# Four PSUM banks for scores and two for maxima in the second half of an attention

## The chip, the cores and the metric

One core of one Trainium2 chip. The metric is device time in microseconds (us) of one execution of the whole program, the median of the runs. Times within a program come from one profiled execution and its trace.

## The reference, cut to what matters

A "macaron" block on 2048 rows of 256: a feed-forward layer (FFN), an attention, the same FFN again, each behind a layer norm and added to its input.

```python
x = x + 0.5 * ffn(layernorm(x), ...)     # 256 -> 2048 -> 256, 4-bit weights
x = x + attn(layernorm(x), ...)          # 16 heads of 16, causal, S = 2048
x = x + 0.5 * ffn(layernorm(x), ...)

# attn
scores = einsum('bqhd,bkhd->bhqk', q, k) / sqrt(16)
scores = where(causal, scores, min)
o = einsum('bhqk,bkhd->bqhd', softmax(scores), v) @ Wo.T + bo
```

## The kernel before, in words

The kernel writes out by hand the order of every engine's work, and engines wait for each other on semaphores. The attention is cut into groups of 4 heads by 512 queries (a quarter of the rows, `qt` 0 to 3), 16 groups in all. The first 8 groups (`qt` 0 and 1) are the first half, the other 8 the second; each half is followed by the second FFN on its rows. A step `d` is one group and one block `kb` of 128 keys: 48 steps (0 to 47) in the first half, 112 (48 to 159) in the second, where a group has 12 or 16.

In a step TensorE computes, for each head `j` of the four, the scores of 128 keys against up to 512 queries (`score`, matmul L875: four matmuls of 32 output rows that run side by side, one PSUM bank in all). ScalarE takes the exponential of each bank into the ring `prob` in SBUF (L1364, one bank each; from step `TAILS[h]` on L1369, two banks each). On the diagonal POOL zeroes what the mask hides (L693). One step later TensorE multiplies `prob` with V into bank 6 (`weigh`, L964: fp32, four heads side by side).

The exponential needs each query's maximum. This kernel computes it ahead of time, by scores of its own: `maxima(n)` on TensorE (L903, 128 queries by up to 512 keys, one bank), read by VectorE (L1578 a reduction over 512 columns; L1581 with the mask on the diagonal over 128 to 512 columns, ended by a short read of the accumulator). The maxima are turned (L914) and stored next to the queries, so that the score matmul subtracts them. There are 640 maxima. 319 are done in the first half and beside the FFNs; the last 321 (`LATE` on) are spread over steps 48 to 137 by `late_quota` and `max_steps`, three or four a step. `maxima_behind(d, j)` says behind which score they stand: with four, one behind each score, with three, one behind each of the scores 1, 2 and 3. Behind the four scores of a step follows `weigh(d - 1)`. Steps 138 to 159 have no maxima left (`TAILS[1]` = 138).

TensorE thus runs, in program order: score, maximum, score, maximum, score, maximum, score, maximum, product with V. Eight PSUM banks are shared out by `score_bank` and `max_bank`: maxima cycle through banks 0 to 2 (`MBANKS` = 3), scores through 3 to 5 (`SBANKS` = 3), bank 6 holds the output (`O0`), bank 7 the turns (`X0`). From step 138 on the scores have banks 2 to 5 (`TAIL_BANKS` = 4). A score waits until the exponential has read the score before it in the same bank (`scores_before`, in `score`), a maximum until VectorE has read the one `MBANKS` before it (`max_read`, in `maxima`):

```python
if scores_before(n):
    pe.wait_ge(s["exp"], scores_before(n)[-1] + 1)
...
if bridge + MBANKS <= n < N_HALF or n >= LATE + MBANKS:
    pe.wait_ge(s["max_read"], n - MBANKS + 1)
```

Of the kernel before, what the change touches and what calls it, by code (L numbers as in the profile page):

```python
# [46 lines left out]
MBANKS = 3  # L47
# [5 lines left out]
def build_program(nc, h, Wq, bq, Wk, bk, Wv, bv, Wo, bo, gW, gS, uW, uS, dW, dS, out):  # L53
# [6 lines left out]
    with outer:  # L60
# [67 lines left out]
        def program(s, t):  # L128
# [36 lines left out]
            SPLIT = begin[NG_H]  # L165
# [7 lines left out]
            def key_load(g, c):  # L173

                return loads.index((g // NG_H, groups[g][1], c))

            def key_slot(r):
                return (0, 1, 2, 3, 4, 5, 0, 2, 1, 3, 4, 0, 5, 2, 7, 6, 1, 3, 4, 0, 5, 2, 7, 1)[r]

            def loads_before(r):  # L180
                return [e for e in range(r) if key_slot(e) == key_slot(r)]
# [20 lines left out]
            N_HALF = NHQ * len(chunks)  # L202
# [42 lines left out]
            LATE = N_HALF + N_MID  # L245
# [95 lines left out]
            S0, M0, O0, X0 = 3, 0, 6, 7  # L341
# [3 lines left out]
            TAIL_BANKS = 4  # L345

            def half_of(d):
                return int(d >= SPLIT)

            def score_bank(n):  # L350
                h = half_of(n // 4)
                if n < 4 * TAILS[h]:
                    return S0 + (n - 4 * HALVES[h][0]) % SBANKS
                return 2 + (n - 4 * TAILS[h]) % TAIL_BANKS

            def scores_before(n):

                return [e for e in range(4 * HALVES[half_of(n // 4)][0], n) if score_bank(e) == score_bank(n)]

            def max_bank(n):  # L360
                if n < N_EARLY:
                    return 4 + early_place["max", n] % 2
                if n < N_EARLY + N_BRIDGE:
                    return (2, X0)[(n - N_EARLY) % 2]
                if N_HALF <= n < LATE:
                    return 4 + mid_place["max", n] % 2
                return M0 + n % MBANKS

            def turn_bank(g):
                if turn_at[g] == -2:  # L370
# [11 lines left out]
            with ExitStack() as st:  # L382
# [78 lines left out]
                def queries(g):  # L461

                    return (q_early if g % QSLOTS < 2 else q_more)[:, g % 2]

                def keys(r):

                    slot = key_slot(r)
                    return (k_early, k_more, k_late, k_last)[slot // 2][:, slot % 2]
# [4 lines left out]
                with nc.Block() as block:  # L473
# [249 lines left out]
                    def _(pe):  # L723
# [127 lines left out]
                        def score(d, j):  # L851
                            g, kb = steps[d]
                            at = first_query(groups[g][0], kb)
                            n = 4 * d + j
                            h = half_of(d)
                            if kb == 0 and j == 0:
                                pe.wait_ge(s[f"max_in{g % 4}"], 16 * (g // 4 + 1))
                                if g == 0:
                                    pe.wait_ge(s["ones"], 64)
                                if g == 4:  # L860
                                    pe.wait_ge(s["ones"], 96)
                                if g == NG_H + 2:
                                    pe.wait_ge(s["ones"], 128)
                            if n == 4 * TAILS[h]:
                                pe.wait_ge(s["max_read"], (N_HALF, NHQ * len(chunks))[h])
                            if scores_before(n):
                                pe.wait_ge(s["exp"], scores_before(n)[-1] + 1)
                            elif h and n == 4 * SPLIT:
                                pe.wait_ge(t["product"], 2 * NQ)
                                pe.wait_ge(s["max_read"], LATE)  # L870
                                pe.wait_ge(s["x_free"], max(turn_use[g] for g in MID_TURNS.values()) + 1)
                            part = slice(0, KR + NPART)
                            c, o = divmod(kb, SUB)
                            for r in range(0, P, 32):
                                last = nc.tensor.matmul(psum[r:r + 32, score_bank(n), at:BT], keys(key_load(g, c))[part, j, o * P + r:o * P + r + 32],  # L875
                                                        queries(g)[part, j, at:BT], start=True, stop=True, skip_group_check=True)
                            last.then_inc(s["scored"], 1)

                        def maxima(n):
                            e, hd = divmod(n, NHQ)  # L880
                            g, i, c = chunks[e]
                            qt, r = groups[g][0], key_load(g, c)
                            if i == 0 and hd == 0:
                                pe.wait_ge(s[f"q_in{g % QSLOTS}"], 16 * (g // QSLOTS + 1))
                                pe.wait_ge(s[f"kv_in{key_slot(r)}"], 48 * (len(loads_before(r)) + 1))
                            bridge = N_EARLY + N_BRIDGE
                            if bridge + MBANKS <= n < N_HALF or n >= LATE + MBANKS:
                                pe.wait_ge(s["max_read"], n - MBANKS + 1)
                            elif bridge <= n < N_HALF:
                                pe.wait_ge(s["max_read"], bridge)  # L890
                                pe.wait_ge(s["full"], NU * NB)
                                pe.wait_ge(s["v"], SUB * NB)
                            elif N_EARLY + 2 <= n < bridge:
                                pe.wait_ge(s["max_read"], n - 1)
                            elif n == N_EARLY + 1:
                                pe.wait_ge(s["x_free"], turn_use[EARLY - 1] + 1)
                            cols = BT if c < qt else P * (i + 1)
                            if n < N_EARLY or N_HALF <= n < LATE:
                                nc.tensor.matmul(psum[:, max_bank(n), 0:cols], queries(g)[0:KR, hd, i * P:(i + 1) * P],  # L899
                                                 keys(r)[0:KR, hd, 0:cols], start=True, stop=True).then_inc(s["max_scored"], 1)  # L900
                            else:
                                for k in range(0, P, 32):
                                    last = nc.tensor.matmul(psum[k:k + 32, max_bank(n), 0:cols], queries(g)[0:KR, hd, i * P + k:i * P + k + 32],  # L903
                                                            keys(r)[0:KR, hd, 0:cols], start=True, stop=True, skip_group_check=True)
                                last.then_inc(s["max_scored"], 1)
# [12 lines left out]
                        def slot_step(work, u):  # L918

                            kind, n = work[u]  # L920
                            if u >= 2:
                                kind_2, n_2 = work[u - 2]
                                if kind_2 == "max":
                                    pe.wait_ge(s["max_read"], n_2 + 1)
                                else:
                                    pe.wait_ge(s["x_free"], turn_use[n_2] + 1)
                            if kind == "max":
                                maxima(n)
                            else:
                                turn_max(n)  # L930
# [142 lines left out]
                        for b in range(NB):  # L1073
                            pe.wait_ge(s["xt_lo"], F_USE[b] + 1)
                            for q in range(NQ):
                                n = JOB_OF.get(q) if b == 0 else None
# [800 lines left out]
```

## Time and profile before

| | |
|---|---|
| runs | 1048.62, 1049.1, 1050.09 us; median 1049.1 |
| profiled execution | 1049.06 us, of which the span from first to last instruction is 1047.3 |
| busy share of the span | TensorE 97%, VectorE 66%, ScalarE 53%, POOL 9% |
| mean granted clock of TensorE | 0.996 |
| attention, second half, steps with maxima | about 637 to 857 us |

Shares over the whole span mix the FFNs, where TensorE works alone for long, with the attention, where three engines are busy. The stretch that matters is read by itself. In the rows, PE is TensorE's matmuls, PEld its weight loads (which run ahead, beside earlier matmuls), DVE is VectorE, ACT ScalarE, POOL GpSimd. "[0.30 <-PE psum L903]" is idle time of the engine before the row and what ended it.

### The profile page before, as it was taken

How to read it: one execution, taken by the hardware profiler on the slowest of the kernel's cores; microseconds unless marked ns; L12 is line 12 of the kernel's file. 1: busy time of each engine (PE TensorE's matmuls, PEld its weight loads, DVE VectorE, ACT ScalarE, POOL GpSimd, SP SyncE). 2: the span in 40 equal slices, each digit the busy share in tenths (PEclk: the TensorE clock that was granted, in tenths of full speed). 3: DMA queues.
4: the chain of work that ended last, by engine and by line, in shares of the span. 5: the costliest groups of instructions: out<-in, count | busy, mean ns of one | idle time of the engine just before them, and what ended most of it. 6: DMA issues, size and time to landing. Idle time of an engine off the chain costs nothing.

```text
span 1047.3 us, 23461 instructions
## 1 busy us (share of the span) xinstructions
PE 1012.5 (97%) x9550; PEld 701.3 (67%) x9550; DVE 696.3 (66%) x1605; ACT 553.2 (53%) x1008; POOL 98.4 (9%) x337
## 2 busy tenths in 40 slices
PE   7999999999999799989999999999999989999998
PEld 5888888887887444348877774444444334588887
DVE  7986545657647688756778877889889852443333
ACT  6754442442343677762422226787887877633332
POOL 0000000000000336320000000121021111100000
PEclk9999999999999999999999999999999999999999
DMA  7000043043031363130000002121210100000000
GB/s 209 1 23 14 1 138 75 2 136 77 1 81 62 96 163 85 53 76 18 1 1 21 1 1 63 38 47 34 58 39 2 23 3 2 1 1 1 21 1 21
DMA packets 85283, 44.20 MB, mean 42 GB/s; under 512 B 48056, under 2 KB 85176, under 8 KB 85176
## 3 DMA queue, kind: packets, MB, share of 16 engines
q1 hardware_dynamic: 85176, 42.71, 15.7%
q8 instruction: 75, 1.23, 0.5%
q14 instruction: 32, 0.26, 0.1%
HBM read 25.63 MB, written 16.78 MB: 40 GB/s over the span
## 4 chain that ended last, share of the span: by engine, by line
PE 86%; DVE 8%; ACT 3%; issue 2%; DMA 1%; POOL 0%; SPq 0%; ACTq 0%; POOLq 0%; DVEq 0%
PE psum L1034 17%; PE psum L779 16%; PE psum L875 10%; PE psum L964 9%; PE psum L794 8%; PE psum L1053 8%; PE psum L903 7%; PE psum L899 3%; DVE attn_part_max L1578 3%; PE psum L826 2%; ACT attn_prob L1369 2%; PE psum L1009 1%; PE psum L838 1%; PE psum L123 1%; PE psum L976 1%
## 5 line engine op out<-in xcount | busy, mean ns | idle before, releaser
L1364 ACT ACTIVATE attn_prob<-psum 128x512 f32<-128x512 f32 (+3 forms) x508 | 236.4, 544 | 70.2 <-PE psum L875 68.4
L1578 DVE TENSOR_REDUCE attn_part_max<-psum 128x1 f32<-128x512 f32 x384 | 241.8, 684 | 31.6 <-PE psum L899 16.9
L779 PE MATMUL psum<-ffn_xt,all_w_hi 128*128 128x512 f32 x512 | 165.9, 405 | 0.0
L964 PE MATMUL psum<-attn_prob,attn_vals 128*32 128x512 f32 (+3 forms) x1280 | 145.9, 530 | 4.1 <-POOL attn_prob L693 3.6
L1581 DVE CUSTOM_DVE_ANT_0 attn_junk<-psum,attn_mask 128x128 bf16<-128x128 f32 (+3 forms) x256 | 116.0, 489 | 42.3 <-PE psum L903 25.7
L1405 ACT ACTIVATE ffn_act_out<-psum 128x512 f32<-128x512 f32 x64 | 38.3, 599 | 142.7 <-PE psum L1034 142.0
L1053 PE MATMUL psum<-all_w_hi,ffn_inner 128*128 128x256 f32 x512 | 103.3, 287 | 0.2
L779 PEld LDWEIGHTS psum<-ffn_xt,all_w_hi 128*128 128x128 f32 x512 | 91.8, 190 | 16.7
L779 PE MATMUL psum<-ffn_xt,all_w_lo 128*128 128x512 f32 x256 | 101.3, 396 | 0.0
L794 PE MATMUL psum<-all_w_hi,ffn_inner 128*128 128x256 f32 x512 | 100.5, 281 | 0.4 <-DVE all_x L1529 0.2
L693 POOL TENSOR_SCALAR_AFFINE_SELECT attn_prob<-attn_prob 128x128 f32<-128x128 f32 x256 | 72.7, 299 | 263.1 <-ACT attn_prob L1364 202.2
L1242 ACT ACTIVATE ffn_act_out<-psum 128x512 f32<-128x512 f32 x64 | 38.2, 597 | 98.1 <-PE psum L779 97.9
L1517 DVE TENSOR_TENSOR ffn_inner<-ffn_act_out,ffn_inner 128x512 fp32r<-128x512 f32 x64 | 44.1, 689 | 63.6 <-ACT ffn_inner L1248 63.3
L1034 PE MATMUL psum<-ffn_xt_odd,all_w_hi 128*128 128x512 f32 x256 | 85.2, 414 | 0.0
L794 PEld LDWEIGHTS psum<-all_w_hi,ffn_inner 128*128 128x128 f32 x512 | 82.5, 188 | 3.3 <-issue 1.1
L1053 PEld LDWEIGHTS psum<-all_w_hi,ffn_inner 128*128 128x128 f32 x512 | 82.9, 189 | 2.1 <-DVE ffn_inner L1680 0.6
L1034 PE MATMUL psum<-ffn_xt_even,all_w_hi 128*128 128x512 f32 x256 | 83.5, 407 | 0.2 <-DVE ffn_xt_even L1675 0.2
L1685 DVE TENSOR_TENSOR ffn_act_out<-ffn_act_out,psum 128x512 f32<-128x512 f32 x64 | 43.8, 685 | 58.8 <-ACT ffn_act_out L1405 58.5
L1411 ACT ACTIVATE ffn_inner<-ffn_act_out 128x512 fp32r<-128x512 f32 x64 | 40.4, 631 | 63.4 <-PE psum L1053 53.4
L1053 PE MATMUL psum<-all_w_lo,ffn_inner 128*128 128x256 f32 x256 | 71.4, 279 | 0.0
L794 PE MATMUL psum<-all_w_lo,ffn_inner 128*128 128x256 f32 x256 | 71.2, 278 | 0.0
L1369 ACT ACTIVATE attn_prob<-psum 128x1024 f32<-128x1024 f32 (+3 forms) x66 | 53.6, 868 | 22.3 <-PE psum L875 21.9
(168 smaller groups left out, 1646.7 us busy)
## 6 DMA issues: line engine op xcount, KB each, us to landing
qk_rows<-qkv_parts SPq DMA_DIRECT2D x16, 384.0 KB, 2.6
qk_rows<-qkv_parts SPq DMA_DIRECT2D x16, 256.0 KB, 2.9
attn_q_early<-qk_rows SPq DMA_DIRECT2D x8, 384.0 KB, 3.6
attn_k_early<-qk_rows SPq DMA_DIRECT2D x8, 384.0 KB, 4.1
attn_vals<-v_rows SPq DMA_DIRECT2D x48, 64.0 KB, 3.7
attn_q_more<-qk_rows SPq DMA_DIRECT2D x8, 384.0 KB, 3.5
attn_k_more<-qk_rows SPq DMA_DIRECT2D x7, 384.0 KB, 4.5
attn_k_late<-qk_rows SPq DMA_DIRECT2D x6, 384.0 KB, 3.5
```

Of the source, the lines that this page charges most:

```text
L693: nc.gpsimd.affine_select(out=tile, in_=tile, compare_op=ALU.is_ge, fill=0.0, base=0, pattern=[[1, P]], channel_multiplier=-1).then_inc(s[ ...
L779: last = nc.tensor.matmul(psum[:, 2 * m + q % 2, :], w_part[a][:, 3 * g + m, pl, o:o + P], xt[:, b % 2, c, pl, :], start=(n == 0), stop=(n ...
L794: last = nc.tensor.matmul(psum[:, ACC + i // 2, (i % 2) * H:(i % 2 + 1) * H], inner[:, a, q % 2, i * P:(i + 1) * P], w_part[e][:, 3 * (c / ...
L875: last = nc.tensor.matmul(psum[r:r + 32, score_bank(n), at:BT], keys(key_load(g, c))[part, j, o * P + r:o * P + r + 32], queries(g)[part, ...
L903: last = nc.tensor.matmul(psum[k:k + 32, max_bank(n), 0:cols], queries(g)[0:KR, hd, i * P + k:i * P + k + 32], keys(r)[0:KR, hd, 0:cols], ...
L964: last = nc.tensor.matmul(psum[32 * hd:32 * hd + 32, O0, at:BT], vals[:, key_slot(r) * SUB + kb % SUB, VALUES_AT[hd]:VALUES_AT[hd] + 32], ...
L1034: last = nc.tensor.matmul(psum[:, 2 * m + q % 2, :], w_part[a][:, 3 * g + m, pl, o:o + P], xt2[b % 2][:, c, pl, :], start=(n == 0), stop=( ...
L1053: last = nc.tensor.matmul(psum[:, ACC + i // 2, (i % 2) * H:(i % 2 + 1) * H], inner2[:, a, q % 2, i * P:(i + 1) * P], w_part[e][:, 3 * (c ...
L1364: nc.scalar.activation(prob[:, n % PRING, at:BT], psum[:, score_bank(n), at:BT], ACT.Exp).then_inc(s["exp"], 1)
L1369: nc.scalar.activation(prob[:, n % PRING:n % PRING + 2, at:BT], psum[:, bank:bank + 2, at:BT], ACT.Exp).then_inc(s["exp"], 2)
L1578: nc.vector.tensor_reduce(to, psum[:, bank, :], AX.X, ALU.max).then_inc(s["max_read"], 1)
L1581: nc.vector.tensor_tensor_reduce(out=junk[:, hd % 2, 0:cols], in0=psum[:, bank, 0:cols], in1=mask[:, BT - cols:BT], scale=1.0, scalar=STAR ...
```

## The change

In the second half of the attention scores cycle through four banks (2 to 5) from its first step, and maxima through two (0 and 1). A maximum waits for the read of the one two before it, a score for the exponential of the one four before it. The first half, the maxima beside the FFNs and steps 138 to 159 keep their banks. The line that chooses between one-bank and two-bank exponentials (L1362) is as before.

```diff
             def score_bank(n):
                 h = half_of(n // 4)
+                if h:
+                    return 2 + (n - 4 * SPLIT) % TAIL_BANKS
                 if n < 4 * TAILS[h]:
                     return S0 + (n - 4 * HALVES[h][0]) % SBANKS
                 return 2 + (n - 4 * TAILS[h]) % TAIL_BANKS
...
-                return M0 + n % MBANKS
+                return M0 + n % (MBANKS if n < N_HALF else 2)
...
-                            if bridge + MBANKS <= n < N_HALF or n >= LATE + MBANKS:
+                            if bridge + MBANKS <= n < N_HALF:
                                 pe.wait_ge(s["max_read"], n - MBANKS + 1)
+                            elif n >= LATE + 2:
+                                pe.wait_ge(s["max_read"], n - 1)
```

## Rows read from the trace of the kernel before

**Rows 1.** Busy time by engine, steps 48 to 137 and the stretch behind them.

```profile
core 0: us, PE busy (x) PEld busy (x) DVE busy (x) ACT busy (x) POOL busy (x), PEclk, DMA share, GB/s
637.20:857.00 219.80, 215.74 (x3468) 90.83 (x3472) 186.38 (x440) 175.38 (x373) 31.75 (x118) 1.00 0.13 31
...
857.00:905.85 48.85, 43.67 (x575) 17.75 (x567) 12.24 (x34) 37.69 (x46) 8.87 (x35) 1.00 0.01 2
```

**Rows 2.** The chain of waits, 637.2 to 857, shares by line.

```profile
by line: PE psum L875 32.4%; PE psum L964 29.7%; PE psum L903 27.2%; DVE attn_part_max L1578 3.7%; ACT attn_prob L1364 2.3%; PE psum L976 1.6%; issue 1.2%; DMA attn_q_more<-attn_max_rows 1.0%; DVE attn_junk L1581 0.4%; ACT attn_prob L1369 0
```

**Rows 3.** The chain in order of time (start, us, what), two steps.

```profile
652.65 0.86 PE psum L964 x8
653.52 0.22 PE psum L875 x4
653.73 0.22 PE psum L903 x4
...
655.04 0.22 PE psum L903 x4
655.26 0.86 PE psum L964 x8
...
657.87 0.86 PE psum L964 x8
```

**Rows 4.** Timeline (start, us): four exponentials; maxima and their reads.

```profile
653.84 2.07 ACT L1364 ACTIVATE attn_prob<-psum 128x512 f32<-128x512 f32 x4 [0.39 <-PE psum L875]
...
794.17 0.39 PE L903 MATMUL psum<-attn_k_more,attn_q_more 96*32 96x512 bf16 x4
...
794.62 7.37 DVE L1578 TENSOR_REDUCE attn_part_max<-psum 128x1 f32<-128x512 f32 x12 [0.30 <-PE psum L903]
...
795.36 0.10 PEld L903 LDWEIGHTS psum<-attn_k_more,attn_q_more 96*32 96x32 bf16 x4 [0.26 <-DVE attn_part_max L1578]
795.36 0.40 PE L903 MATMUL psum<-attn_k_more,attn_q_more 96*32 96x512 bf16 x4
...
799.05 0.10 PEld L903 LDWEIGHTS psum<-attn_k_more,attn_q_more 96*32 96x32 bf16 x4 [0.34 <-DVE attn_part_max L1578]
```

**Rows 5.** Who waited for whom, 637.2 to 857: us in total, times, longest.

```profile
PEld psum L875 <- ACT attn_prob L1364: 48.2, 157, 1.7
...
PEld psum L903 <- DVE attn_part_max L1578: 17.9, 64, 0.5
...
PEld psum L903 <- DVE attn_part_max L1581: 4.3, 14, 0.4
```

**Rows 6.** Groups by form, 637 to 857: busy us, mean ns | idle before.

```profile
L903 PE MATMUL psum<-attn_k_more,attn_q_more 96*32 96x512 bf16 x252 | 24.2, 381 | 0.0
...
L1581 DVE CUSTOM_DVE_ANT_0 attn_junk<-psum,attn_mask 128x128 bf16<-128x128 f32 x24 | 6.7, 289 | 3.8 <-PE psum L903 3.7
...
L903 PE MATMUL psum<-attn_k_last,attn_q_more 96*32 96x256 bf16 x48 | 3.4, 273 | 0.0
```

**Rows 7.** Timeline of VectorE: two reads of 256 columns on the diagonal.

```profile
695.33 0.42 DVE L1581 CUSTOM_DVE_ANT_0 attn_junk<-psum,attn_mask 128x256 bf16<-128x256 f32 x1
695.67 0.08 DVE L1581 DVE_READ_ACCUMULATOR2_ANT attn_part_max<- 128x1 f32 x1
695.67 0.42 DVE L1581 CUSTOM_DVE_ANT_0 attn_junk<-psum,attn_mask 128x256 bf16<-128x256 f32 x1
```

**Rows 8.** Timeline of TensorE behind step 138: pauses before scores and products.

```profile
861.30 0.62 PE L875 MATMUL psum<-attn_q_more,attn_k_last 99*32 99x512 bf16 x8 [0.41 <-ACT attn_prob L1369]
...
863.83 1.06 PE L964 MATMUL psum<-attn_prob,attn_vals 128*32 128x512 f32 x8 [0.19 <-POOL attn_prob L693]
...
865.50 0.85 PE L964 MATMUL psum<-attn_prob,attn_vals 128*32 128x384 f32 x8 [0.17 <-POOL attn_prob L693]
```

## The prediction, made blind

> **What bounds the kernel now.** I read the stretch that the change touches first, by engine: steps 48 to 137, the 90 steps of the second half in which maxima are still being computed, take 219.8 us. TensorE is busy 215.74 of them at a granted clock of 1.00 (2.4 GHz), VectorE 186.38, ScalarE 175.38 [rows 1]. A busy TensorE says little while matmuls overlap, so I go on to the chain of waits: 32.4 + 29.7 + 27.2 = 89.3% of the stretch is scores (L875), products with V (L964) and maxima (L903) one after the other; VectorE's reads of maxima (L1578) hold 3.7%, ScalarE's exponentials (L1364) 2.3% [rows 2]. In order of time a step is eight pieces of 0.22 us, score and maximum in turn, and one of 0.86, the product with V; the products start at 652.65, 655.26 and 657.87, so 2.61 us a step and nothing between [rows 3]. A step with three maxima has one piece less: 2.39. VectorE needs four reads at a pitch of 7.37/12 = 0.614, so 2.46, and ScalarE 2.07 for four exponentials [rows 4]: both fit below TensorE, VectorE with 0.15 to spare. TensorE's stream is the bound, and it runs in program order: whatever it waits for before one maximum delays every score and product behind it.
>
> The waits seem to say otherwise: TensorE's weight loads waited 48.2 us for exponentials before scores (157 times), and 17.9 + 4.3 us for VectorE before maxima [rows 5]. But these are waits of weight loads, which run ahead; the matmuls before them are still streaming (the chain has no hole there), so nearly all of it is hidden. What is not hidden is at most the 219.8 - 215.74 = 4.1 us in which TensorE is idle.
>
> **The change, part by part.** *Scores on four banks.* Score n now waits for exponential n-4 instead of n-3. It adds no instruction. Exponentials were already one bank each in these steps, so that part of its description moves nothing; steps 138 to 159 keep their four banks and their two-bank exponentials. The gain lies between 0 and all of ScalarE's share of the chain, 2.3% of 219.8 = 5.1 us.
>
> *Maxima on two banks.* Maximum n now waits until VectorE has read n-2, not n-3. The third maximum of a step needs the bank of the first, and behind the waiting maximum stand the next score, the last maximum and the product; ScalarE waits for those scores, VectorE for that maximum. The durations:
> - From a maximum's matmul to its read: 794.17 to 794.62, so 0.45 [rows 4].
> - From the start of a read to the next matmul in its bank: the read that started at 794.62 lets the load and matmul of three maxima later go at 795.36, so 0.74; the seventh read starts at 794.62 + 6 x 0.614 = 798.30 and frees the maximum at 799.05, 0.75 [rows 4]. I take 0.75. It cannot be below the read's pitch, 0.614; above it I allow one weight load more, 0.10 [rows 4], which makes 0.85.
>
> A step with four maxima, from its first score at 0: first maximum at 0.22, read at 0.67, so its bank is free at 0.67 + 0.75 = 1.42, while TensorE would be at the third maximum at 1.09: a pause of 0.33. The second read starts at 0.67 + 0.61 = 1.28 and frees its bank at 2.03, while TensorE, already late, comes to the fourth maximum at 1.42 + 0.44 = 1.86: 0.17 more. The product follows at 2.25 and ends at 3.11, so the step takes 3.11 for 2.61: **+0.50**. The next step starts clean: the last read runs from 2.51 to 3.12, under the product, and the next first read can come at 3.11 + 0.67. A step with three maxima: the first follows the second score, at 0.44; read at 0.89; free at 1.64, where TensorE comes at 1.31: **+0.33**.
>
> Maxima on the diagonal read 128 to 512 columns, 24 of each, 96 of the 321, and are quicker on both engines. With 256 columns the piece on TensorE is 0.11, the matmul takes 0.27 and not 0.38 [rows 6], so its read comes 0.34 after it; the reads have a pitch of 0.35, and the accumulator's read that ends one is over 0.43 after its start [rows 7], so with the 0.07 of before the bank is free after 0.50. The same chain: first read at 0.56, second at 0.91, third maximum at 1.06 (TensorE: 0.87), fourth at 1.41, product from 1.52 to 2.38, for 2.17 without a pause: +0.21. Likewise +0.06, +0.35 and +0.51 for 128, 384 and 512, a mean of 0.28; with three maxima 0.22.
>
> Eighteen of the 90 steps have scores narrower than 512 (384, 256 and 128 columns, six each). There TensorE's stream is shorter and VectorE's 2.46 (1.84 for three reads) sets the step now. At 384 columns, four maxima: reads at 0.61 and 1.23, fourth maximum at 1.98, product of 0.65 from 2.20 to 2.84, so +0.38; with three +0.44 (against TensorE's 1.95). At 256 +0.11 and +0.23; at 128 nothing.
>
> The list of steps (from the schedule in the code): 72 steps of full scores, 42 with four maxima (27 of them free of diagonal ones) and 30 with three (19 free). Sum: 27 x 0.50 + 15 x 0.28 + 19 x 0.33 + 11 x 0.22 = 13.5 + 4.2 + 6.3 + 2.4 = 26.4; the narrow ones 3 x 0.38 + 3 x 0.44 + 5 x 0.11 + 1 x 0.23 = 3.2; together 29.6 us. A TensorE that pauses for VectorE does not pause again for ScalarE in the same step, and the freed score bank helps too: I take off the whole idle time of now, 4.1. Ends for that: 0, and the 13 us that reads and exponentials hold on the chain (3.7% + 2.3%; the chain also counts what a matmul takes to finish) [rows 2]. Result **+25.5 us**.
>
> Nothing else moves: no DMA, table load or step is added; SP's and POOL's queues keep their order; the turns and loads of queries and keys, tied to step numbers, get more time and not less. The profiled execution took 1049.06 us around a span of 1047.3; its sum and the median of the runs (1049.1) are the same, so 1049.1 + 25.5 = 1074.6, **1075 us**.
>
> With the ends of the release: a change of the release moves a step by as much (it ends the last wait), so at 0.614 the four-maxima step is +0.37 and the three-maxima step +0.19, about two thirds of the sum, 20 us, less 13 at most: +7 to +20, 1056 to 1069. At 0.85: +0.60 and +0.43, a quarter more, 37 us, with nothing taken off: 1086.
>
> **The rivals.**
> *Fourth score bank wins* (faster or no change). If the weight loads' 48.2 us of waiting for exponentials [rows 5] were TensorE's own time, the fourth bank would give some of it back. Its place is the score behind each product, its price in the trace at most the 5.1 us above: 1044; and 1049 if the ring of two costs nothing. It decides where the first read's bank is free before TensorE reaches the third maximum, so where read and release take 0.42 and not 0.75. Only reads of 128 columns, 0.29 long, do: 24 of 321 [rows 6]. Chance 0.06, 0.04 of it faster, 0.02 no change. The Trainium skill, Perfetto Trace Analysis, section Identifying the Most-Contended Engine, says that matmul busy share is a poor measure of TensorE and that the busy share of weight loads is a better one; by it TensorE, at 90.83 of 219.80 us [rows 1], would have room, and a wait ahead of its loads would be worth removing. The pieces without a hole [rows 3] speak against that here.
>
> *Half of it* (slower by 7 to 14 us, 1056 to 1063): the release is quicker, and all waits of now go under the new pauses. Chance 0.10.
>
> *More than that* (1087 to 1105): after each pause the weight load, 0.10, is no longer hidden [rows 4], and ScalarE, fed late, holds the product back. Against: ScalarE has 0.5 us a step to spare. Chance 0.10.
>
> *The clock falls.* TensorE would now pause twice in 3 us. The stretch right after, 857 to 905.85, has TensorE busy 43.67 of 48.85 us, with pauses of 0.17 to 0.41 us before scores and products, at a granted clock of 1.00 [rows 1, 8]. If it fell to 1.2 GHz all through, TensorE's stream of some 215 us would double: about 1290. Chance 0.01. The Trainium skill, TensorE: Matmul & The Clock Gate, section A second HAM failure mode: psum-queue depth-cycling, describes a kernel whose small idles between groups of matmuls, while cycling through PSUM banks, made the clock swing; the trace here shows such idles at a full clock.
>
> **How the numbers follow.** The forecast, 1064 to 1087, has 0.73; half of it 0.10, more 0.10, faster or same 0.06, the clock 0.01. The range takes in the forecast, half of the smaller case and some of the larger: 1060 to 1092, which leaves out some 0.16. Under 0.2%, 2.1 us, a measurement of this kernel can't be told from no change. Slower 0.94, same 0.02, faster 0.04.
>
> **What would show it.** Right: the stretch from step 48 grows from 220 to about 245 us and everything before and after it stays; four-maxima steps are 3.1 us and not 2.61; the third maximum's weight load waits for VectorE's reads, with TensorE idle before the matmul; waits for exponentials before scores fall to little; VectorE shows a hole of 3.78 - 3.12 = 0.66 once a step, behind its last read. Wrong: steps still at 2.6 (the bank comes free earlier than 0.75), or pauses before scores and products too (larger case), or a granted clock below 1.00.

## The result, and the profile after

The changed kernel takes 1076.93 us (median; 1076.07 to 1077.32) against 1049.5 us before in the same comparison: a ratio of 1.0261, interval 1.0248 to 1.0274. It is slower by 27.4 us; the forecast was 1075.

All of it lies where the banks changed. From the last FFN matmul before step 48 to the first score of step 138 the trace has 634.76 to 883.29 us now, 248.5, where it had 635.12 to 856.24, 221.1: 27.4 us more. From there to the FFN it is 49.53 us for 49.54. The stretches of [rows 1], in the changed kernel (columns as there):

```profile
core 0: us, PE busy (x) PEld busy (x) DVE busy (x) ACT busy (x) POOL busy (x), PEclk, DMA share, GB/s
636.80:883.30 246.50, 228.09 (x3448) 85.01 (x3448) 189.40 (x440) 178.97 (x372) 31.33 (x116) 1.00 0.11 28
883.30:932.90 49.60, 44.43 (x583) 18.20 (x583) 12.43 (x35) 37.71 (x46) 9.28 (x36) 1.00 0.01 2
```

The granted clock stays at 1.00 (2.4 GHz), and VectorE and ScalarE have the same work within some 2%. TensorE was without a running matmul for 4.1 us; now it is for 18.4. These 14.3 us are only half of the loss: a matmul that runs 0.39 us still counts as busy while the next, which in the stream would start 0.22 after it, is held up. Idle time thus shows a part of each pause (0.14 of 0.31 us in the one below). The chain of waits over the stretch, shares by line (L877 scores, L907 maxima, L968 products; for [rows 2]):

```profile
by line: PE psum L968 27.4%; PE psum L907 27.2%; DVE attn_part_max L1582 16.6%; PE psum L877 16.4%; issue 5.6%; DVE attn_junk L1585 3.1%; PE psum L980 1.4%; DVE attn_part_max L1585 1.0%; DMA attn_q_more<-attn_max_rows 0.9%; ACT attn_prob L1
```

VectorE's reads (L1582, L1585) went from about 4% of the chain to 20.7%. One step in order of time shows where they enter it; then the same step on the engines (for [rows 3, 4]):

```profile
653.92 0.86 PE psum L968 x8
654.78 0.22 PE psum L877 x4
655.00 0.25 PE psum L907 x4
655.25 0.02 issue
655.27 0.70 DVE attn_part_max L1582
655.98 0.04 issue
656.02 0.40 PE psum L907 x4
656.42 0.22 PE psum L877 x4
```

```profile
653.75 1.03 PE L968 MATMUL psum<-attn_prob,attn_vals 128*32 128x512 f32 x8
...
654.83 0.39 PE L907 MATMUL psum<-attn_k_late,attn_q_more 96*32 96x512 bf16 x4
...
655.27 0.39 PE L907 MATMUL psum<-attn_k_late,attn_q_more 96*32 96x512 bf16 x4
655.27 2.49 DVE L1582 TENSOR_REDUCE attn_part_max<-psum 128x1 f32<-128x512 f32 x4 [0.61 <-PE psum L907]
655.49 0.39 PE L877 MATMUL psum<-attn_q_early,attn_k_more 99*32 99x512 bf16 x4
656.02 0.10 PEld L907 LDWEIGHTS psum<-attn_k_late,attn_q_more 96*32 96x32 bf16 x4 [0.64 <-DVE attn_part_max L1582]
656.02 0.40 PE L907 MATMUL psum<-attn_k_late,attn_q_more 96*32 96x512 bf16 x4
656.25 0.39 PE L877 MATMUL psum<-attn_q_early,attn_k_more 99*32 99x512 bf16 x4
656.62 0.10 PEld L907 LDWEIGHTS psum<-attn_k_late,attn_q_more 96*32 96x32 bf16 x4 [0.48 <-DVE attn_part_max L1582]
...
656.84 1.03 PE L968 MATMUL psum<-attn_prob,attn_vals 128*32 128x512 f32 x8
```

The first maximum's matmul starts at 654.83, its read at 655.27 (0.44 later), and the third maximum, which needs that bank, at 656.02: 0.75 after the read began and 1.19 after the first maximum. The score before it started at 655.49 and its piece of the stream is 0.22, so the pause is 655.71 to 656.02, 0.31. The fourth maximum is at 656.62, with a second, shorter pause of 0.15. VectorE was idle 0.61 us before the first read. The product of the step before started at 653.75, this one starts at 656.84: 3.09 us a step.

Who waited for whom, over the stretch (for [rows 5]): waits for the reads went up to 76.7 us, those for exponentials were halved to 24.5, and the time followed the first.

```profile
PEld psum L907 <- DVE attn_part_max L1582: 55.0, 100, 0.8
...
PEld psum L877 <- ACT attn_prob L1368: 24.5, 80, 0.7
PEld psum L907 <- DVE attn_part_max L1585: 21.7, 47, 0.8
```

### The profile page after: what moved, and what is told of

The parts are those of the page before. It is cut to its first block, busy times and chain, and to the rows that moved or that the text cites. A ratio compares the mean times of both kernels' runs of the same rounds, so it can differ in the third digit from the quotient of the medians.

```text
span 1074.3 us, 23462 instructions
## 1 busy us (share of the span) xinstructions
PE 1024.9 (95%) x9550; PEld 695.5 (65%) x9550; DVE 699.4 (65%) x1605; ACT 556.9 (52%) x1008; POOL 98.3 (9%) x337
## 4 chain that ended last, share of the span: by engine, by line
PE 81%; DVE 11%; issue 3%; ACT 3%; DMA 1%; POOL 0%; SPq 0%; ACTq 0%; DVEq 0%; POOLq 0%
PE psum L1038 16%; PE psum L781 15%; PE psum L968 9%; PE psum L796 8%; PE psum L1057 8%; PE psum L907 7%; PE psum L877 7%; DVE attn_part_max L1582 6%; PE psum L903 3%; PE psum L828 2%; ACT attn_prob L1373 2%; PE psum L1013 1%; DVE attn_junk L1585 1%; PE psum L840 1%; PE psum L123 1%
## 5 line engine op out<-in xcount | busy, mean ns | idle before, releaser
L1368 ACT ACTIVATE attn_prob<-psum 128x512 f32<-128x512 f32 (+3 forms) x508 | 239.6, 541 | 93.5 <-PE psum L877 91.0
L1582 DVE TENSOR_REDUCE attn_part_max<-psum 128x1 f32<-128x512 f32 x384 | 243.5, 684 | 51.8 <-PE psum L907 34.5
L968 PE MATMUL psum<-attn_prob,attn_vals 128*32 128x512 f32 (+3 forms) x1280 | 146.0, 531 | 4.1 <-POOL attn_prob L695 3.6
L1585 DVE CUSTOM_DVE_ANT_0 attn_junk<-psum,attn_mask 128x128 bf16<-128x128 f32 (+3 forms) x256 | 117.1, 489 | 46.0 <-PE psum L907 29.1
```

What stands on the lines that cost most here:

```text
L968: last = nc.tensor.matmul(psum[32 * hd:32 * hd + 32, O0, at:BT], vals[:, key_slot(r) * SUB + kb % SUB, VALUES_AT[hd]:VALUES_AT[hd] + 32], ...
L1368: nc.scalar.activation(prob[:, n % PRING, at:BT], psum[:, score_bank(n), at:BT], ACT.Exp).then_inc(s["exp"], 1)
L1582: nc.vector.tensor_reduce(to, psum[:, bank, :], AX.X, ALU.max).then_inc(s["max_read"], 1)
L1585: nc.vector.tensor_tensor_reduce(out=junk[:, hd % 2, 0:cols], in0=psum[:, bank, 0:cols], in1=mask[:, BT - cols:BT], scale=1.0, scalar=STAR ...
```

## The experiments

In all of them a "step" is the time from one product with V to the next, away from the diagonal and from group ends; before: 2.61 with four maxima, 2.46 with three; changed: 3.10 and 2.72 (means).

**One part alone: maxima on two banks, scores on three.** The changed kernel without

```diff
-                if h:
-                    return 2 + (n - 4 * SPLIT) % TAIL_BANKS
```

> The changed kernel with its scores back on three banks (3 to 5), maxima on two; bank 2 stays unused. Theory (the maxima's ring of two is the whole cost, the fourth score bank hides in its pauses): the same as the changed kernel within 2 us, 1075 to 1079, four-maxima steps 3.1 us, three-maxima steps 2.7. Rival 1 (the fourth bank does gain its 4 to 5 us, and the ring costs more than it seems): 1081 or more. Rival 2 (four score banks are part of the slowdown): under 1074.

Measured: 1078.12 us (1077.96 to 1078.39), ratio to before 1.0277, interval 1.0262 to 1.0293. The intervals of this kernel and of the changed one overlap; the steps are 3.10 and 2.72 as there. So the maxima's ring of two alone makes the slowdown. Beside it the fourth score bank is worth little: the 88 intervals between products sum to 243.6 us here and to 242.8 in the changed kernel, and the 0.8 us lie in five steps with maxima of 128 columns on the diagonal (step 62: 2.30 here, 2.17 with four).

**The mirror: scores on two banks, maxima on three.** The kernel before with

```diff
-                    return S0 + (n - 4 * HALVES[h][0]) % SBANKS
+                    return S0 + (n - 4 * HALVES[h][0]) % (2 if h else SBANKS)
```

> The kernel before with scores on two banks and maxima on three: the mirror of the change, to test the arithmetic of a ring of two in TensorE's order. Theory, worked as in the prediction with ScalarE's rows (a score's exponential starts 0.50 after its matmul, takes 0.60, pitch 0.52, release 0.07): the third score of a step waits until 1.17, the fourth until 1.69, so four-maxima steps 2.99 us and three-maxima steps 2.98, where they are 2.61 and 2.46 now; some +32 us, 1077 to 1087. Rival (TensorE's waits for exponentials are hidden even then, as the 48 us of the trace before were): under 1060.

Measured: 1083.98 us (1083.4 to 1084.91), ratio 1.0334, interval 1.0318 to 1.0349. The first full steps are 2.94 to 2.95, whatever their maxima. The chain in order of time in this kernel (L875 scores, L964 products):

```profile
648.73 0.25 PE psum L875 x3
...
649.06 0.61 ACT attn_prob L1364
649.67 0.04 issue
649.71 0.40 PE psum L875 x4
```

The third score waits for the first score's exponential, in plain sight of the chain. Waits that cost little with three banks, 48.2 us of them as they were, cost 35 us in a ring one bank shorter. The arithmetic (2.98 to 2.99, 1077 to 1087) holds for another engine's ring.

**The order instead of the banks.** The changed kernel, its maxima placed otherwise in TensorE's program: behind the scores `j` = 1 and 3 and behind the product (4) with three maxima, behind 0, 2, 3 and the product with four.

```diff
+late = [n for n, a in enumerate(max_at) if a == d] if d >= SPLIT else []
+order = {3: (1, 3, 4), 4: (0, 2, 3, 4)}.get(len(late))
...
-for n in maxima_behind(d, j):
+for n in (maxima_behind(d, j) if order is None else [m for m, k in zip(late, order) if k == j]):
     maxima(n)
...
 weigh(d - 1)
+for n in ([] if order is None else [m for m, k in zip(late, order) if k == 4]):
+    maxima(n)
```

> The changed kernel (two banks for maxima) with the same maxima moved in TensorE's order: with three, behind the second and fourth score and behind the product; with four, behind the first, third and fourth score and behind the product. Same instructions, same banks. Theory (a maximum pauses because the one two before it was issued less than 1.20 us earlier): three-maxima steps 2.4 us, four-maxima steps about 2.9 (0.11 and 0.17 of pauses are left), so about 17 us less than the changed kernel: 1057 to 1064. Rival (the rate of two banks limits, whatever the order, or the pauses have another cause): 1073 or more.

Measured: 1059.68 us (1059.58 to 1060.63), ratio 1.0104, interval 1.0088 to 1.0121: 17 us less than the changed kernel with the same banks and the same instructions. Steps are 2.39 and 2.90. The chain over a step of three maxima, from product to product (the maximum right behind the first product is the last of the step before):

```profile
644.68 0.86 PE psum L968 x8
645.54 0.22 PE psum L907 x4
645.75 0.43 PE psum L877 x8
646.19 0.22 PE psum L907 x4
646.41 0.43 PE psum L877 x8
646.84 0.22 PE psum L907 x4
647.06 0.86 PE psum L968 x8
```

With three, maxima of the same bank now stand 1.30 and more apart and nothing waits. So the pause comes from the distance in TensorE's order between two maxima of one bank, not from the number of banks as such.

**The read cut short.** The changed kernel with VectorE's reads of full maxima from `LATE` on cut to 256 columns:

```diff
-nc.vector.tensor_reduce(to, psum[:, bank, :], AX.X, ALU.max)
+nc.vector.tensor_reduce(to, psum[:, bank, 0:BT // 2 if n >= LATE else BT], AX.X, ALU.max)
```

> The changed kernel with VectorE's reads of full maxima in steps 48 to 137 cut to the first 256 of 512 columns, so the maxima leave out half of those keys. Theory (read plus release, 0.75, is what the third maximum waits for): a read of some 0.41 at a pitch of 0.35 frees the bank 0.48 after its start, so a four-maxima step pauses 0.06 and a three-maxima step 0.06; what stays is the diagonal's reads: 1051 to 1057. Rival (the wait is for the semaphore and the weight load, not the read's length): 1068 or more.

Measured: 1056.12 us (1055.69 to 1056.59), ratio 1.0068, interval 1.0053 to 1.0083. Steps: 2.68 and 2.45. In the chain of this kernel the third maximum's piece is 0.28 in a three-maxima step, 0.06 over its plain 0.22:

```profile
647.37 0.22 PE psum L877 x4
647.59 0.28 PE psum L907 x4
647.87 0.86 PE psum L968 x8
```

The length of the read carries the price; 21 us of the 27 go with it.

**The other part alone: four score banks, three for maxima.** The kernel before, scores also in bank 7, with waits where a turn or gather uses that bank:

```diff
+                if h and n < 4 * TAILS[h]:
+                    return (3, 4, 5, X0)[n % 4]
...
+                            if h and j == 3 and d < TAILS[h]:
+                                uses = [turn_use[e] for e in turned(d)] + ([gather_use[gathered(d)]] if gathered(d) is not None else [])
+                                if uses:
+                                    pe.wait_ge(s["x_free"], max(uses) + 1)
+                                if d == SPLIT:
+                                    pe.wait_ge(t["added"], 4)
...
+if SPLIT < d < TAILS[1]:
+    pe.wait_ge(s["exp"], 4 * d)    # ahead of turn_max and of gather
```

> The kernel before with the other part alone: scores on four banks (3, 4, 5 and 7), maxima still on three. Bank 7 is also that of the turns and gathers, so 12 times in the stretch TensorE has to wait there for ScalarE or VectorE, which the change itself does not; about 0.5 to 1 us each. Theory (the fourth score bank is worth a short pause in three-maxima steps and nothing else): three-maxima steps away from turns 2.39 us and not 2.46, four-maxima steps 2.61 as before, the whole between 1050 and 1060 for the shared bank. Rival (waits for exponentials hold TensorE back): four-maxima steps well under 2.6, or the whole below 1047.

Measured: 1054.93 us (1053.22 to 1055.34), ratio 1.0048, interval 1.0033 to 1.0063. Products start at 640.81, 643.20, 645.80, 648.19, 650.80: steps of 2.39 and 2.60 to 2.61. So away from the diagonal the fourth bank removes 0.07 us from a three-maxima step and nothing from a four-maxima one. The whole is slower because bank 7 is shared: seven steps, six with a gather and one right behind (61, 77, 78, 89, 105, 117, 133), take 9.9 us more than before. Among their waits (a score for VectorE's normalising):

```profile
PEld psum L883 <- DVE all_heads L1617: 9.1, 6, 1.7
```

The other 81 intervals together take 4.5 us less than before, most of it in steps with short maxima on the diagonal (step 71: 2.31 before, 1.91 here). There TensorE's own work is short enough for the score ring to hold it up. In the kernel before, step 72 shows it, with four maxima of 256 columns; the fourth score's piece is 0.39 for its 0.22, behind a wait for an exponential:

```profile
695.48 0.39 PE psum L875 x4
```

```profile
695.47 0.10 PEld L875 LDWEIGHTS psum<-attn_q_early,attn_k_early 99*32 99x32 bf16 x4 [0.38 <-ACT attn_prob L1364]
```

The rival of this experiment thus holds in these steps, and not in those with full maxima.

**Three maxima, one score earlier.** The kernel before, banks as there:

```diff
+                if d >= SPLIT and len(mine) < 4:
+                    return mine[j:j + 1]
```

> The kernel before, banks as there (three and three); in steps of the second half with three maxima these stand behind the first, second and third score and not behind the second, third and fourth. Theory: in those steps the fourth score now comes at 1.31 us and not at 1.09 after the first, past the 1.17 at which the first score's bank is free, so the step goes from 2.46 to 2.39: 30 steps, some -2 us, 1046 to 1048. Rival (the 0.07 is VectorE's or an issue gap): no change within 0.2%.

Measured: 1048.07 us (1047.59 to 1048.89), ratio 0.9989, interval 0.998 to 0.9998. Products at 640.08, 642.47, 645.07, 647.46: again 2.39 and 2.60. Placing the maxima gives the three-maxima steps away from the diagonal what the fourth bank gave them. In the whole it is 1.3 us; the interval lies just under 1, and the size under the 0.2% of the prediction. Summed from the products' starts in the two timelines, the 58 intervals between products that touch no narrow step (up to step 137) make 142.9 us for 144.8, the 30 that do 70.5 for 70.0.

**Maxima by the width of the scores.** The kernel before, `late_quota` in proportion to the columns of each step's scores:

```diff
-return (d - SPLIT + 1) * (NHQ * len(chunks) - LATE) // 90
+def width(e):
+    return BT - max(0, P * (steps[e][1] - SUB * groups[steps[e][0]][0]))
+return sum(width(e) for e in range(SPLIT, d + 1)) * (NHQ * len(chunks) - LATE) // sum(width(e) for e in range(SPLIT, SPLIT + 90))
```

> The kernel before, banks as there; the 321 maxima are spread over steps 48 to 137 in proportion to the width of the step's scores (four in steps of 512 columns, three, two and one in the narrower) and not evenly. Theory (in the 18 narrow steps VectorE's three or four reads set the pace while TensorE idles, in full steps TensorE does with 0.15 us of VectorE to spare): narrow steps lose the 9 to 10 us by which reads exceed TensorE's stream, full steps gain none; with diagonals and starts of groups in the way some -4 to -9 us: 1040 to 1045. Rival (the lost time of those steps is the start of a group or the mask): within 2 us of before.

Measured: 1046.63 us (1045.51 to 1047.19), ratio 0.9974, interval 0.9964 to 0.9984: 2.7 us, not 4 to 9. The 30 intervals at narrow steps fell from 70.0 to 64.7 us; the 58 others rose from 144.8 to 147.3, as 27 more full steps have four maxima and each added maximum is another piece on the engine that bounds them. The expectation had counted the gain and not that price.

**Both.** The last two edits together.

> Both of the last two together: maxima spread by the width of the scores, and in steps with fewer than four maxima these stand behind the first scores. Theory: as the kernel with the spread by width alone, within 1 us, as nearly all full steps then have four maxima. Rival: another 2 us less.

Measured: 1044.13 us (1043.33 to 1045.41), ratio 0.9951, interval 0.9939 to 0.9964. The rival was right: narrow intervals fall on to 62.8 us, the others stay at 147.3. Exponentials' share of the chain shows the difference, by width alone and then with both (L1366 and L1368):

```profile
by line: PE psum L877 33.2%; PE psum L966 31.0%; PE psum L905 27.1%; ACT attn_prob L1366 3.7%; issue 1.8%; PE psum L978 1.6%; ACT attn_prob L1371 1.1%; DVE attn_junk L1583 0.3%; ACT attn_max_rows L1297 0.1%; PE psum L916 0.1%; ACTq L1365 0.
```

```profile
by line: PE psum L879 32.9%; PE psum L968 30.9%; PE psum L907 26.9%; ACT attn_prob L1368 2.2%; issue 1.9%; ACT attn_prob L1373 1.6%; PE psum L980 1.6%; DMA attn_q_more<-attn_max_rows 1.0%; DVE attn_junk L1585 0.3%; POOL attn_prob L697 0.2%;
```

The likely reason, which no run here separates: a maximum between two scores gives the exponential time; where maxima stand behind the last scores, scores follow each other and catch up with their ring of three. This version is 0.5% faster than the kernel before, and faster than the changed one.

## Why the prediction was right, point by point

- *What bounds the stretch.* TensorE's stream in program order: yes. Taking maxima out of its way without touching a bank (the order, 17 us) or shortening the other engine's read (21 us) gave back most of the loss.
- *The release, 0.75, and the start of a read, 0.45.* 0.75 and 0.44 in the changed kernel. Four-maxima steps: 3.10 for the forecast 3.11. Three-maxima steps: 2.72 for 2.72 (2.39 + 0.33). VectorE's hole before the first read is 0.61 for 0.66.
- *The three-maxima step of before was mis-sized.* The prediction took it as one piece less than the other, 2.39. It was 2.46, for a real wait of 0.07 for the exponential: that is why the change costs such a step 0.26 and not 0.33. Two experiments show the 0.07 as the score ring's, by a fourth bank and by order. In all 30 such steps that is 2.1 us. The flat 4.1 us taken off for "waits of now" was about twice too large for it, and rested on a wrong bound: at such a wait the matmul ahead still counts as busy (before the change a maximum starts at 641.62 and runs 0.39; the late score starts at 641.90), so TensorE's idle time does not limit what waits cost.
- *Steps at the diagonal.* Full steps with diagonal maxima grew by 0.29 with four (forecast 0.28) and 0.11 with three (0.22). The first match is luck: with four maxima of 128, 256, 384 and 512 columns the steps moved by -0.13, +0.13, +0.45 and +0.61, for a forecast of +0.06, +0.21, +0.35 and +0.51. Steps with maxima of 128 columns were waiting for exponentials before the change, and its fourth bank shortened them: step 62 takes 2.30 with three score banks, beside either ring of maxima, and 2.17 in the changed kernel.
- *The narrow steps.* This term failed: the 18 steps grew by 8.1 us, not 3.2. The sum gave each step a product as narrow as its own scores (0.65 at 384 columns), but the product in a step is that of the step before. Step 85 in the changed kernel has scores of 384 columns between two products of 512:

```profile
736.88 0.34 PE L877 MATMUL psum<-attn_q_more,attn_k_last 99*32 99x384 bf16 x4
...
739.06 1.03 PE L968 MATMUL psum<-attn_prob,attn_vals 128*32 128x512 f32 x8
```

  With 0.86 for 0.65 the forecast's step is 3.06; it measured 3.04, for 2.44 before. At 256 and 128 columns the time before was wrong too: counted as in the prediction, from the first score to the end of the product, such steps took 2.18 (four maxima) and 1.53 (three) on average, and not VectorE's 2.46 and 1.84.
- *Errors that met.* The first two steps of the groups behind the narrow ones, twelve in all, grew by 1.2 us, where the terms for full steps give 4.7. The 58 intervals that touch no narrow step grew by 18.8, for 20.9. Together 28.1 for 28.8 between products (27.4 between the marks of the first section); with 0.8 for steps 48 and 49, which lie ahead of these intervals, and less the flat 4.1, the 28.8 are the forecast of 25.5. So the four-maxima steps, on which the mechanism rests, came as reckoned; that the total missed by only 2 us is in part luck.
- *Rivals.* The fourth bank as the outcome, faster or no change, fell. Its gain is real with three banks for maxima: 4.5 us in one trace, outside the seven steps held up at bank 7, near the upper end of the 0 to 5.1 that the prediction allowed it. Beside a ring of two 0.8 us of it are left. The larger case (pauses before scores too) and the clock did not come: scores behind a late maximum follow at once (656.02 to 656.25), and the clock is 1.00 through two pauses a step. Half of it did not come either. One of the prediction's signs missed: waits for exponentials before scores were to fall to little, and 24.5 of 48.2 us stayed.
- *Read with the Trainium skill.* The Trainium skill, Perfetto Trace Analysis, section Identifying the Most-Contended Engine, says to judge how close TensorE is to its peak not by the matmuls' busy share but, among others, by that of weight loads; by it, at 41% (90.83 of 219.80), there was room. In the full steps with four maxima of 512 columns there was none: 2.61 made up of nothing but pieces, and 2.60 to 2.61 with a fourth bank. In the steps with short maxima there was some (2.31 to 1.91). The same skill, TensorE: Matmul & The Clock Gate, section Step-by-step: what each phase is for, says that weight loads are pulled ahead of running matmuls; the trace agrees: 48.2 us of waiting loads beside 4.1 us without a running matmul.

Left open: what sets the time of a group's first two steps; steps 61, 89 and 117 took 2.44 to 2.45 before and after, though the product they start from has only 128 columns.

## What to carry to other kernels

Count a ring of buffers by time, not by number: the next use of a bank may not come sooner than fill, read and release (here 1.19 us) after the last, in the program order of the engine that fills it; then see whether that order has long blocks that help or bunches that hurt. Before moving a buffer from one ring to another, ask of both rings how much of their waiting is visible in the chain, since waits of an engine that runs ahead can be large and nearly free, while its idle time can hide a part of those that are not. And before buying a buffer, try the order: here moving three maxima by one score gave the full steps what a bank gives.

## What the runs showed of the hardware

The sharpness of the edge: with three banks the score ring, with 48.2 us of weight-load waits on it, cost nothing in full steps with four maxima and 0.07 us in those with three, some 4.5 us in all as an estimate from the run with four score banks; with two banks it cost 35 us more. And the regularity: the time from the start of VectorE's 512-column read to the next matmul in its bank was 0.74 and 0.75 us in the three places read, before and after, and a sum of row durations met the four-maxima step to 0.01 us.
